# One slot's distance between gather and scatter in a routed feed-forward block

**Profiler page.** How to read it: one execution, slowest core, us unless ns; L and a number is a source line. 1 busy time by engine, 2 the same in 40 slices (tenths; PEclk the granted TensorE clock), 3 DMA queues, 4 the chain that set the end, 5 groups by cost and what they waited for, 6 DMA issues and landing times.

```text
span 294.5 us, 5132 instructions
## 1 busy us (share of the span) xinstructions
PE 228.6 (78%) x1407; PEld 191.4 (65%) x1408; DVE 144.5 (49%) x465; ACT 98.2 (33%) x296; POOL 113.3 (38%) x109
## 2 busy tenths in 40 slices
PE   8700406099518999999999999999999999899771
PEld 3400305074404998988898989998989888797360
DVE  0899999999585342333333333333333324232054
ACT  3590635143320423333334324334333332421000
POOL 8004051410004155454636454646364645525000
PEclk9965757556955999999999999999999999999965
DMA  6899999980101123324332324233333243423824
GB/s 175 261 380 371 371 371 369 372 284 23 48 1 36 38 36 43 67 38 70 41 66 40 66 36 71 39 68 42 65 39 68 37 60 45 53 36 37 218 85 142
DMA packets 28487, 34.67 MB, mean 118 GB/s; under 512 B 4257, under 2 KB 24157, under 8 KB 28349
## 3 DMA queue, kind: packets, MB, share of 16 engines
q1 hardware_dynamic: 21757, 25.38, 25.5%
q0 software_dynamic: 6720, 9.18, 20.4%
HBM read 25.51 MB, written 9.04 MB: 117 GB/s over the span
## 4 chain that ended last, share of the span: by engine, by line
PE 52%; DVE 21%; issue 10%; POOL 7%; DMA 7%; ACT 1%; SPq 1%; DVEq 0%; POOLq 0%
PE ps L597 20%; PE ps L586 20%; DVE work_sb L864 7%; DVE top L881 7%; PE ps L438 3%; POOL sum_of_even_slots L427 2%; PE ps L574 2%; POOL sum_of_odd_slots L427 2%; DMA x_sb<-in_x_dram 2%; DMA zT_all<-normed_rows,gather_idx 2%; DMA zT_all<-sum_of_even_slots 2%; POOL zT_all L390 2%; PE ps L525 1%; DMA sum_of_even_slots<-shared,scatter_idx 1%; DVE stats L784 1%
## 5 line engine op out<-in xcount | busy, mean ns | idle before, releaser
L597 PE MATMUL ps<-w_sb,shared 128*128 x350 | 83.3, 385 | 6.3 <-issue 6.0
L586 PEld LDWEIGHTS ps<-shared,slot_w 128*128 128x128 f32 x700 | 83.5, 192 | 2.8 <-ACT shared L742 1.1
L586 PE MATMUL ps<-shared,slot_w 128*128 128x128 f32 x700 | 84.0, 275 | 0.6 <-ACT shared L742 0.6
L597 PEld LDWEIGHTS ps<-w_sb,shared 128*128 128x128 f32 x350 | 63.7, 190 | 18.4 <-issue 11.1
L1084 DVE TENSOR_TENSOR shared<-ps,b_bc 128x256 f32<-128x256 f32 x35 | 14.9, 425 | 90.6 <-PE ps L597 90.6
L751 ACT ACTIVATE shared<-ps,b1T 128x128 f32<-128x128 f32 x175 | 48.9, 371 | 18.0 <-issue 15.4
L390 POOL DMA_INDIRECT zT_all<-normed_rows,gather_idx x35 | 35.2, 1005 | 36.2 <-DVE gather_idx L1032 25.8
L742 ACT COPY shared<-ps 128x256 f32<-128x256 f32 x35 | 13.0, 372 | 103.8 <-PE ps L574 103.8
L427 POOL DMA_INDIRECT sum_of_even_slots<-shared,scatter_idx x18 | 28.9, 1607 | 44.1 <-DVE shared L1086 44.1
L427 POOL DMA_INDIRECT sum_of_odd_slots<-shared,scatter_idx x17 | 28.5, 1674 | 34.4 <-DVE shared L1086 34.4
L1055 DVE COPY slot_w<-w_sb 128x1280 f32 x35 | 30.3, 869 | 21.9 <-issue 21.1
(11 more groups left out here) (162 smaller groups left out, 155.4 us busy)
## 6 DMA issues: line engine op xcount, KB each, us to landing
w_sb<-in_L_ffn_w_dram SPq DMA_DIRECT2D x24, 640.0 KB, 11.5
b_bc<-in_L_ffn_b_dram SPq DMA_DIRECT2D x1, 1536.0 KB
sum_of_even_slots<-zeros SPq DMA_DIRECT2D x1, 1152.0 KB, 13.0
sum_of_odd_slots<-zeros SPq DMA_DIRECT2D x1, 1152.0 KB, 13.8
x_sb<-in_x_dram SPq DMA_DIRECT2D x1, 1024.0 KB, 6.2
normed_rows<-x_sb SPq DMA_DIRECT2D x8, 128.0 KB, 3.1
a_sb<-sum_of_odd_slots SPq DMA_DIRECT2D x4, 256.0 KB, 4.7
zT_all<-sum_of_even_slots SPq DMA_DIRECT2D x4, 256.0 KB, 5.6
```

The lines of the kernel that those rows point to most:

```text
L586: last = nc.tensor.matmul(hT_ps[odd][:, c, :], slot_w1[:, odd, k * HID + c * P:k * HID + (c + 1) * P], zT_sb[:, k, :], start=(k == 0), sto ...
L597: last = nc.tensor.matmul(y_ps[odd], hT_sb[:, odd, c, :], w2_flat[:, bass.ds(e * (HT * D) + c * D, D)], start=(c == 0), stop=(c == HT - 1))
```

**Old kernel.**

| | us |
|---|---|
| median of 3 runs | 297.7 (295.71 to 297.73) |
| the profiled execution's own time | 296.24 |
| its span, first to last instruction | 294.5 |
| busy: TensorE matmuls | 228.6 (78%) |
| busy: TensorE weight loads | 191.4 (65%) |
| busy: VectorE | 144.5 (49%) |
| busy: POOL | 113.3 (38%) |
| busy: ScalarE | 98.2 (33%) |
| first gather issued at | 91.35 |
| last scatter issued at | 271.29 |

**Reference program.**

```python
logits = jnp.einsum('bsh,he->bse', x, Wr) + br
probs = jax.nn.softmax(logits, axis=-1)
top_vals, top_idx = jax.lax.top_k(probs, K)          # K = 3 of E = 12
ew = jax.nn.softmax(top_vals, axis=-1)
for e in range(E):
    sel = top_idx == e
    mask = sel.any(axis=-1)
    cnt = sel.sum()
    w_e = jnp.sum(jnp.where(sel, ew, 0.0)) / jnp.maximum(cnt, 1).astype(ew.dtype)
    h = jax.nn.relu(jnp.einsum('bsh,hi->bsi', x, w1[e]) + b1[e])      # 256 -> 640
    h = jnp.einsum('bsi,ih->bsh', h, w2[e]) + b2[e]                   # 640 -> 256
    out = out + mask[..., None].astype(x.dtype) * (w_e * h)
pooled = out.mean(axis=1)
phi = jax.nn.sigmoid(jax.nn.relu(pooled @ Wp1 + bp1) @ Wp2 + bp2)
out = out * (1.0 - (phi > 0.7)[:, :, None] * 0.8)
```

**Modification.** Before, the loop over slots issued the gather of slot s+3 in front of the scatter of slot s, beginning with s = 1. Now it issues the gather of slot s+4 in front of the scatter of slot s, beginning with s = 0. The first four gathers, in front of the loop, stay as they are, and so does the number of row buffers. The gather of slot s+4 waits until slot s was turned.

```diff
             for s in range(SLOTS):
-                if 1 <= s <= SLOTS - AHEAD:
-                    gather(s - 1 + AHEAD)
+                if s + AHEAD < SLOTS:
+                    gather(s + AHEAD)
 
 
                 pool.wait_ge(y_ready, s + 1)
```

**Forecast.** The prediction took TensorE to bound the slot loop: 30 x 0.39 = 11.7 us gained, less about 1.5 us for other pauses, so 297.7 - 10.2 = 287.5 us. Range: 285 to 293.5 us, 8 chances in 10.

**Effect.** The edit saved 4.4% of the run time.

The changed kernel takes 283.53 us (median of 4 runs, 283.25 to 284.88) against 296.88 us before (median of 4 runs, 295.71 to 297.73). The ratio is 0.9556, with a 95% interval of 0.9529 to 0.9582: it is 4.4% faster. The profiled executions agree: 283.63 us against 296.24 us, and spans of 281.9 us against 294.5 us, 12.6 us less.

What follows compares the result with a forecast made beforehand.

Steps and rivals of the forecast that it cites:

- The cause: TensorE in the slot loop: its stream stands at the turn until rows land, leaving the expert's-number read unhidden; 0.53 us of "issue".
- The price of a slot: Slot loop, turn 4 to turn 34: 30 slots at 4.61 us instead of 5.00 give 11.7 us.
- the deduction of 1.5 us: Slot loop: about 1.5 us taken off the gain for pauses with another cause, such as the loop's branches.
- The start of the sum: Whole kernel before the change: 297.7 us, from which the forecast subtracted 10.2 us.
- The way to a slower kernel: POOL waits for turns, issuing last scatters 0.99 us later, while the expert's-number read keeps TensorE's pauses: about 299 us.
- a full slot of lead: Gathers in the slot loop: each moves one slot, some 4.6 us, ahead, more than the landing takes.

**Why the prediction was right in its direction and its cause, and too small in its size.**

The forecast was 287.5 us with a range of 285.0 to 293.5. The kernel takes 283.53 us (before: 296.88), below the range.

A slot is 128 gathered rows for one expert. The turn is the transpose of a slot's rows on TensorE. Behind it in TensorE's stream stand the read of an expert's number into a register and the second product of the slot before. The main cause of the gain: before, the rows of most slots landed so late that this read, held up by the wait at the turn, left TensorE idle. A slot took 5.00 us on the average and now takes 4.61, and that gives 11.81 of the 12.6 us between the spans of the two profiles.

**The cause held.** The forecast said that TensorE's instruction stream stands at the turn until the gathered rows land, and that the read of the expert's number behind it is then exposed. In the trace before, the read's load started 0.1 to 0.2 us after the landing in every slot from 4 to 34, and the second product never started earlier than 1.0 us after the landing, even where the turn itself was not held up. With the old gathers and only the read put in front of the turn, it started 0.3 us after the landing, and the kernel took 285.91 us against 295.27 for the kernel before on the same chip. Of the 11.81 us won between the turns of slots 4 and 34, 9.15 us went with that edit alone, and the other 2.66 us only with earlier gathers. The Trainium skill, "DMA: Bandwidth & Descriptors", section "Latency and other measured facts", gives a `tensor_load` a floor of about 600 ns. The trace does not agree, if the page means this instruction: the TENSOR_LOAD in the read took 298 ns at the least and 303 in the median of 35, and the measurement decides. The 0.7 us between 1.0 and 0.3 are that load with the register arithmetic around it and the check behind it. The traces agree that it runs ahead: with the read put in front, the load of slot 4 started at 108.0, during a first product and 2.1 us before the turn at 110.13. No run here shows the depth.

**The price of a slot held.** The forecast reckoned with 4.61 us a slot in place of 5.00, or 11.7 us. Measured: 4.61 us a slot, and 11.81 us between the same two turns.

**The step that failed is the deduction of 1.5 us** "for pauses that have another cause, such as the loop's branches". There are none, and the term measures 0: TensorE's idle time in front of the second products is 0.0 us in the profile after, and the turns follow each other every 4.61 us through the whole loop, branches included. The trace before had shown as much: from the turn of slot 10 to that of slot 11, with a branch of the loop between them, it took 4.61 us.

```profile
140.56 0.38 PE L574 MATMUL ps<-ident,zT_all 128*128 128x128 f32 x2
...
145.17 0.38 PE L574 MATMUL ps<-ident,zT_all 128*128 128x128 f32 x2
```

The term also set the range: without it the forecast's own sum gives 286.0 us, only 1.0 us above the range's lower end.

**Small terms were left out.** Turn 4 came 0.27 us earlier relative to turn 3, and the end behind the last turn shrank by 0.29 us. Another 0.25 us of the spans' difference lies ahead of turn 3, where TensorE does the same in both kernels. The start of the sum, 297.7 us, was also at the upper edge of the kernel before: its median over four runs is 296.88. From there, with 12.6 us, the sum would have been 284.3 us. The remaining 0.75 us are less than the spread of single runs of the kernel before (295.71 to 297.73).

**The way to a slower kernel did not come about.** The fear was that POOL would wait for a turn in front of each scatter and that the read's pause would stay, for about 299 us. In the trace after, the gathers behind the first one have 0.30 us of "issue" ahead of them, as before, and none waits for a turn. Even a kernel in which each gather sits between a result and its scatter, and delays that scatter by 1.3 to 1.7 us (the first by 2.1), takes 283.63 us: POOL and the scatters have that much room.

**The gain lies in each gather's lead.** With only the gather of slot 4 moved, the kernel took 294.44 us against 295.27: from slot 5 on the pauses were there again. With each gather moved ahead of one scatter only, the rows landed 1.2 to 2.6 us ahead of their turns, and the whole gain was there. The forecast counted on a full slot of lead. In the kernel before, the second product follows the landing by at most 1.15 us and the turn by at least 0.22 us, so some 0.9 us ahead of the turn should be enough; this is an estimate from these two figures, and no run held every slot at that lead.

**What to carry to other kernels.**

In this kernel a wait in TensorE's instruction stream delayed what stood behind it in that stream, a register read included, and not just the instruction that needed the data: rows that arrived in time for their turn still exposed a read of some 0.7 us behind it. So look at "issue" pauses one instruction after a wait, look for register reads there in the view of their line, compare the landing with the pause and not with the consumer, and either issue the transfer earlier or put the register read in front of the wait; here each alone brought most or all of the gain. When a clean slot stands in the trace (4.61 us here, inside the same loop), take it as the price of all slots once the cause of the others is gone, and deduct nothing without a row for it.

**What the runs showed of the hardware that was not expected.**

For some slots a gather's landing time is much the same in every kernel: slot 26 takes 3.6 to 4.0 us from issue to landing, and slots 30 to 34 take 3.6 to 4.0 us wherever the trace shows them, while most others take 2.7 to 3.4 us. In the kernel before, the last slots were also the slowest, 5.28 to 5.40 us from turn to turn from turn 29 on. It fits the program, in which the empty rows of a slot all gather the same DRAM row and the last slots may be empty throughout, but no run took that apart.

The pause was shorter in the page than in its effect: 6.0 us of "issue" stood ahead of the second products in the profile before, and 11.81 us were won in the loop. Part of a pause lies under the modelled end of the turn (0.38 us long, with the next product 0.22 us behind its start where nothing is late), and a second product behind a pause takes 2.42 us and not 2.32. The spacing of the turns shows the whole price.

The load of the expert's number has no fixed price. It took 0.30 us in the median of the kernel before, and 0.50 in the kernel in which each gather sits in front of a scatter:

```profile
L604 PEldq TENSOR_LOAD <-slot_expert x35: 298/303/501, 99.2 to 264.9; - x35
...
L604 PEldq TENSOR_LOAD <-slot_expert x35: 302/498/617, 99.0 to 252.3; - x35
```

There it cost no time, because it was hidden. What lengthens it no run took apart.
